# Graph layer with residual and normalisation: the last batch's tail in three parts in place of two

## The diff under test

The last batch's aggregation, copy, mixing, residual sum, statistics and moments go in three parts of 256, 128 and 128 columns. The square roots, reciprocals, centring, scaling and stores stay in two parts of 384 and 128; those of the first now wait for the moments of the first two parts. The three mixed parts lie in three PSUM banks. The mixing of batch 6 comes after four chunks of the first sum, where it came after three.

```diff
+SUM_PARTS = (range(0, 2), range(2, 3), range(3, 4))
 LAST_PARTS = (range(0, 3), range(3, 4))
...
-        last_into = (acc[:, LAST % 2, :], scores[1][:, 0, :])
+        last_into = (acc[:, LAST % 2, :], scores[1][:, 0, :], scores[2][:, 0, :])
+        last_mix_into = (scores[0][:, 0, :], scores[0][:, 1, :], scores[1][:, 1, :])
...
             def aggregate_last(i, chunks):
-                part = LAST_PARTS[i]
+                part = SUM_PARTS[i]
...
             def mix_last(i):
                 pe.wait_ge(last_copied, i + 1)
-                mix(LAST_PARTS[i], scores[0][:, i, :]).then_inc(last_mixed, 1)
+                mix(SUM_PARTS[i], last_mix_into[i]).then_inc(last_mixed, 1)
...
-            aggregate_last(0, range(0, 3))
+            aggregate_last(0, range(0, 4))
             mix_batch(LAST - 1)
-            aggregate_last(0, range(3, NCH))
+            aggregate_last(0, range(4, NCH))
             aggregate_last(1, range(0, 4))
             mix_last(0)
             aggregate_last(1, range(4, NCH))
+            aggregate_last(2, range(0, 4))
             mix_last(1)
+            aggregate_last(2, range(4, NCH))
+            mix_last(2)
...
             def copy_last(i):
-                at = columns(LAST_PARTS[i])
+                at = columns(SUM_PARTS[i])
...
             def root_last(i):
                 at = chunks_of(LAST_PARTS[i])
-                act.wait_ge(last_moments, i + 1)
+                act.wait_ge(last_moments, i + 2)
...
-            copy_last(0)
-            copy_last(1)
+            for i in range(len(SUM_PARTS)):
+                copy_last(i)
...
             def last_sums(i):
-                part = LAST_PARTS[i]
+                part = SUM_PARTS[i]
...
-                                        scores[0][:, i, 0:len(part) * P].rearrange("p (k c) -> p k c", c=C),
+                                        last_mix_into[i][:, 0:len(part) * P].rearrange("p (k c) -> p k c", c=C),
...
             def last_moments_of(i):
-                at = chunks_of(LAST_PARTS[i])
+                at = chunks_of(SUM_PARTS[i])
...
-            last_sums(0)
-            last_moments_of(0)
-            last_sums(1)
-
-            last_moments_of(1)
+            for i in range(len(SUM_PARTS)):
+                last_sums(i)
+                last_moments_of(i)
             last_reciprocals(0)
...
-            dve.wait_ge(last_moments, 2)
+            dve.wait_ge(last_moments, 3)
...
-            pool.wait_ge(last_moments, 1)
+            pool.wait_ge(last_moments, 2)
```

## What the kernel has to compute

```python
Q = einsum('bnc,oc->bno', x, Wq) + bq
K = einsum('bnc,oc->bno', x, Wk) + bk
V = einsum('bnc,oc->bno', x, Wv)
score = einsum('bnc,bmc->bnm', Q, K)
score = softmax(score, axis=1)
score = einsum('bnm,mc->bnc', score, adj)
out = einsum('bnm,bmc->bnc', score, V)
y = layernorm(x + out)        # over the 64 channels, eps 1e-5
```

## Baseline

| | |
|---|---|
| median of 3 runs | 173.96 us (173.76 to 174.51) |
| profiled execution | 174.51 us, span 172.6 us |
| mean granted TensorE clock | 0.994 |
| busy share of the span | PE 96%, VectorE 74%, ScalarE 61%, GpSimd 42% |
| chain that ended last | PE 96%, VectorE 2%, ScalarE 1% |

### One profiled run, no edit

How to read it: one execution, slowest core, us unless ns; L and a number is a source line. 1 busy time by engine, 2 the same in 40 slices (tenths; PEclk the granted TensorE clock), 3 DMA queues, 4 the chain that set the end, 5 groups by cost and what they waited for, 6 DMA issues and landing times.

```text
span 172.6 us, 3277 instructions
## 1 busy us (share of the span) xinstructions
PE 166.5 (96%) x1248; PEld 107.6 (62%) x1248; DVE 127.7 (74%) x256; ACT 105.4 (61%) x183; POOL 71.8 (42%) x66
## 2 busy tenths in 40 slices
PE   7999999999999999999999999999999999999980
PEld 7888888878787899445455654454563444343560
DVE  1359395988798884778779969988996899335543
ACT  4567407687698861886955867786586498012223
POOL 0799990633605420041040634280073046827143
PEclk9999999999999999999999999999999999999997
DMA  5999871600340142307016034303501101212111
GB/s 156 341 394 400 224 285 44 138 0 4 69 115 0 26 102 63 123 13 169 0 27 159 0 111 115 81 2 111 134 4 61 61 0 62 65 63 59 61 66 61
DMA packets 9344, 17.13 MB, mean 99 GB/s; under 512 B 1264, under 2 KB 2672, under 8 KB 9328
## 3 DMA queue, kind: packets, MB, share of 16 engines
q1 hardware_dynamic: 9184, 16.72, 32.4%
q10 hardware_dynamic: 144, 0.20, 0.3%
HBM read 10.62 MB, written 2.10 MB: 74 GB/s over the span
## 4 chain that ended last, share of the span: by engine, by line
PE 96%; DVE 2%; ACT 1%; issue 0%; DVEq 0%
PE acc L462 29%; PE scores L374 28%; PE acc L447 16%; PE scores L389 7%; PE acc L489 4%; PE acc L389 3%; PE scores L336 3%; PE acc L473 3%; PE acc L499 2%; DVE stats L776 1%; PE scores L473 1%; ACT y L636 0%; DVE y L771 0%; DVE moments L783 0%; PE scores L489 0%
## 5 line engine op out<-in xcount | busy, mean ns | idle before, releaser
L565 ACT ACTIVATE probs<-scores,neg_max 128x1024 f32<-128x1024 f32 x64 | 71.5, 1117 | 38.3 <-DVE neg_max L674 38.3
L674 DVE TENSOR_REDUCE neg_max<-scores 128x1 f32<-128x1024 f32 x64 | 75.0, 1215 | 11.3 <-PE scores L374 11.3
L462 PE MATMUL acc<-probs,ax_scaled 128*64 128x512 f32 x224 | 51.5, 597 | 0.0
L462 PEld LDWEIGHTS acc<-probs,ax_scaled 128*64 128x64 f32 x224 | 14.9, 136 | 26.2 <-issue 25.9
L846 POOL TENSOR_TENSOR ax_scaled<-ax,recip 128x512 f32<-128x512 f32 (+2 forms) x8 | 7.5, 938 | 48.2 <-DVE recip L691 38.8
L374 PE MATMUL scores<-qk_high 64*128 64x512 f32 x64 | 27.0, 422 | 0.0
L374 PE MATMUL scores<-qk_high,k_high 64*128 64x512 f32 x64 | 26.9, 421 | 0.0
L374 PE MATMUL scores<-qk_high,k_low 64*128 64x512 f32 x64 | 24.9, 389 | 0.0
L374 PE MATMUL scores<-qk_high,qk_low 64*128 64x512 f32 x64 | 24.9, 389 | 0.0
L374 PE MATMUL scores<-qk_low,k_high 64*128 64x512 f32 x64 | 24.9, 388 | 0.0
L374 PE MATMUL scores<-qk_low,qk_high 64*128 64x512 f32 x64 | 24.8, 388 | 0.0
(11 more groups left out here) (80 smaller groups left out, 256.1 us busy)
## 6 DMA issues: line engine op xcount, KB each, us to landing
adj_raw<-adjT SPq DMA_DIRECT2D x5, 512.0 KB, 6.4
x_nodes<-xn SPq DMA_DIRECT2D x8, 256.0 KB, 5.1
x_half<-xT SPq DMA_DIRECT2D x8, 256.0 KB, 3.0
k_high<-qk_high SPq DMA_DIRECT2D x16, 128.0 KB, 2.3
k_low<-qk_low SPq DMA_DIRECT2D x16, 128.0 KB, 2.4
x_own<-x_rows SPq DMA_DIRECT2D x8, 256.0 KB, 2.6
out<-normed SPq DMA_DIRECT2D x7, 256.0 KB, 2.0
early_raw<-adj_early SPq DMA_DIRECT2D x8, 192.0 KB, 4.8
```

The lines of the kernel that those rows point to most:

```text
L462: last = nc.tensor.matmul(acc[rows(h), b % 2, :], ax_scaled[:, b % 2, j, :], probs[:, b % HEAD, j, h * BANK:(h + 1) * BANK], start=(j == 0 ...
L565: nc.scalar.activation(probs[:, par, j, :], buffer_of(j)[:, :, :].rearrange("p h m -> p (h m)"), ACT.Exp, bias=neg_max[:, par, j:j + 1], a ...
L674: nc.vector.tensor_reduce(neg_max[:, batch % HEAD, j:j + 1], buffer_of(j)[:, :, :].rearrange("p h m -> p (h m)"), AX_X, ALU.max, negate=Tr ...
```

## Forecast, written ahead of the run

The last batch's chain was taken to bound the kernel, with TensorE stalled before the first mix: mix near 164.7, last aggregation to 168.0, plus 0.7 to 168.7, moving the end about +0.4 us, to 174.4 us, between 173.8 and 175.0.

## Measured

About level: a run takes 0.44% more time than it did.

The changed kernel takes 175.14 us (median of 22 runs, 174.44 to 176.84); the kernel before, run beside it, takes 174.44 us (22 runs, 173.76 to 177.89). The ratio is 1.0044, 95% interval 1.0027 to 1.0060: slower by 0.8 us (0.5 to 1.0). The first three runs of the kernel before had a median of 173.96 us.

A forecast was written before the change was run, and what follows sets the result against it.

The forecast's parts named there:

- Matmul time goes by columns, so three parts cost TensorE what two did: TensorE, last batch: 12 records of 384 columns took 1.94 us, 16 of 128 took 0.87, so the third part adds no cost.
- The copy waits for the square root until about 164.2: ScalarE, first part: copy due at 163.1 us, but batch 6's square root ahead of it ends near 164.2.
- the first mix starts near 164.7 and TensorE stands idle for 0.8 us: TensorE, last batch: after a 256-column copy of about 0.39 us the first mix starts near 164.7, leaving about 0.8 us idle.
- The last aggregation ends at 168.0: TensorE: from 164.7, mix 0.45, half sums 0.87 and 0.87, mix 0.22, half sum 0.87 us, to 168.0.
- Copy, hand-overs and mix then add 0.7 us: After the last aggregation: these add 0.7 us, so VectorE can add the last part at about 168.7, against 168.31 before.
- VectorE no longer limits: VectorE at the tail: no longer the limit, but the stall costs more than that gave.
- About +0.4 us: End of the kernel: reciprocals, scalings and both stores move by about +0.4 us, 0.25%.
- The forecast that the time stays within 0.5%: Whole kernel: within 0.5% with chance 0.84; faster by over 0.5% with 0.04, slower with 0.12.
- The strongest way to the other side: ScalarE's copy gets through with little delay, the last part's add starts near 167.95, and the kernel takes 173.6 us.

## Review

### Why the mechanism was right, and the time and the size were not

The main cause of the measured loss (ratio 1.0044, interval 1.0027 to 1.0060) is a stall of TensorE of about 0.8 us before the last batch's first mix. With 256 in place of 384 columns the first part's sum ends earlier, so its copy is due earlier; but ScalarE has the square root of batch 6's variance ahead of that copy, and the square root waits for moments that VectorE finishes only at 163.9 us. With the copy put ahead of the square root, the first mix starts 0.87 us after the start of the second part's sum, whose first half keeps TensorE busy until then; in the changed kernel it starts 1.66 us after it (164.56 - 162.90), and 0.62 us of that stand in the trace as idle time. Two independent repairs show the cause. With the copy put ahead of the square root, the tail (from the start of the last batch's first sum to the start of the last scaling) took 10.54 us; with more sums put ahead of the first mix, and the copy as late as ever, it took 10.53 us; with the change it took 11.37 us, and before it 10.74. With batch 6 mixed one chunk earlier, which halved the stall, it took 10.95 us. Up to the start of the last residual sum, three parts without the stall gain 0.24 us (9.34 against 9.58) and the stall costs 0.84 (10.18 against 9.34), so 0.60 is lost.

Point by point, with each step of the prediction in short:

- Matmul time goes by columns, so three parts cost TensorE what two did: right. With nothing to wait for, the work from the first sum to the end of the last aggregation took 8.5 us in three parts (159.18 to 167.68 with the copy put first), as in two (158.73 to about 167.18, that is 16 records of 0.87 us behind the first mix, which ended at 166.31). In streams, 16 records of 128 columns took 0.87 us and 16 of 256 took 1.73. The Trainium skill, "TensorE: Matmul & The Clock Gate", section "Single matmul latency", gives for a single bf16 matmul a time that grows with the output columns over the clock and has a constant on top; the growth with the columns agrees with these float32 records, the constant was not measured by itself here.
- The copy waits for the square root until about 164.2, the first mix starts near 164.7 and TensorE stands idle for 0.8 us: right in its mechanism, and near in its size; the copy started at 164.14, the mix at 164.56, and 0.79 us was lost. A 256-column copy was put at 0.39 us and took 0.36. The first part's sum ended at 163.07 by its record, and its copy did not pass the square root that was still waiting. The Trainium skill, "PSUM — Partial Sum Buffer", section "Engine vs sequencer instructions", says that ScalarE's queue is strictly first in, first out; the trace agrees.
- The last aggregation ends at 168.0: it ended at 168.08, but in part by luck. The first mix started 0.14 us earlier than forecast and, behind the idle time, took 0.66 us on the chain in place of the 0.45 in the sum.
- Copy, hand-overs and mix then add 0.7 us, so VectorE adds the last part at 168.7: this is the term that was mis-sized. They took 168.92 - 168.08 = 0.84 us: copy 0.29, mix 0.46, hand-overs 0.09. The prediction does not say how it split the 0.7. The trace of the kernel before had a last mix of 0.44 us, and about 0.8 us from the end of its last aggregation to the end of that mix. So VectorE took up the last part at 168.92, 0.61 us later than before and not 0.4.
- VectorE no longer limits: right; it waited 0.73 us for the last mix, where before it had no idle time there.
- About +0.4 us: too small. The tail grew by 0.63 us, and the ratio gives 0.8 us (0.5 to 1.0). The forecast that the time stays within 0.5% fits the 0.44%, but the interval reaches 0.60%.
- 174.4 us, between 173.8 and 175.0: missed, at 175.14. The larger share of that miss is no mechanism: the 0.4 us was added to 173.96 us, the median of three runs, and 22 runs of the same kernel have a median of 174.44. The five traces reach the last batch's first sum at 158.73 to 159.44 us, so what lies ahead of the tail alone moves a single execution by up to 0.7 us. On 174.44 us the same forecast gives 174.84, which is still 0.3 us short.
- The strongest way to the other side, 173.6 us if the copy gets through with little delay: the condition did not hold in the changed kernel. Where the stall was taken out, the tail was 0.2 us shorter than before, not the 0.36 us of that price (173.96 less 173.6). Of the two repaired kernels' times, ratios 1.0005 (0.9985 to 1.0026) and 0.9976 (0.9951 to 1.0000), neither shows clearly whether three parts, well ordered, beat two.

What three parts could bring was small from the start: before the change the last mix ended near 168.0 us by its record, and VectorE, busy with the 384 columns, took it up at 168.31. Finishing VectorE's other work sooner could win only those 0.3 us, and the traces of the repaired kernels show 0.2.

### What to carry to other kernels

Making an early part shorter moves its hand-over forward, so look at what else stands in the queue of the engine that takes it over: an instruction that had time to spare and cost nothing (here a square root, behind which the copy still waited 0.43 us for TensorE's sum) becomes what holds up the hand-over as soon as that part ends early. The remedy is either to put the copy ahead of the instruction that waits for something else, or to give the matmul engine enough other work to cover the wait; either took the whole loss of the tail away here (10.54 and 10.53 us, against 10.74 before the change). And a change of a few tenths of a microsecond is to be forecast on a base of many runs, or as a difference.

### What was not expected of the hardware

A short group of matmuls has two prices. Four records of 128 columns added 0.22 us to the chain in a running stream (166.96 to 167.18 us), but what waited for their result waited longer: in the same stream they took 0.39 us from their start to their end by their record (166.79 to 167.18), and VectorE's sum began at 167.23. From an idle TensorE it was 0.46 us on the chain until VectorE's sum was released (168.43 to 168.89; the same 0.46 in the three other traces with three parts).

TensorE's granted clock did not fall through the gap: 1.000 over the changed kernel's span, its level of 2.4 GHz.

ScalarE's copies took 0.28, 0.49 and 0.60 us for 128, 384 and 512 columns, so (0.60 - 0.28) / 384 = 0.83 ns a column on a fixed 0.17 us or so; the 256 columns took 0.38 us where ScalarE had been idle, and 0.36 right behind the square root. The Trainium skill, "ScalarE: Activation LUTs", section "Step-by-step: what each stage is for", states 0.833 ns an element for each lane once the pipeline is full; the 0.83 of the traces agrees.
